# Two post-norm transformer blocks on 8 cores: Gelus of three row slots and their output rounds moved behind the last exponential, their first products moved out by VectorE, last accumulators copied in two parts, planner's tables replaced

### What is the reference?

```python
x = _layernorm(x + _L0_attn_ref(x, ...))  # 8 heads of 128, 2 latent K/V groups of 32, causal softmax
x = _layernorm(x + _L0_ffn_ref(x, L0_ffn_rhs))  # rows and weight rounded to int8, one 128x128 product
x = _layernorm(x + _L1_attn_ref(x, ...))  # 16 heads of 8, rotary, causal softmax
x = _layernorm(x + _L1_ffn_ref(x, W1, b1, W2, b2))  # ternary weights, 128 -> 512, exact Gelu, 512 -> 128
```

### What was edited?

1. The four `H` products of slots 0 to 2 and the `O` rounds of these slots become seven `late` steps. They use two of the three score banks `ps_s`, once the last `max` has left them, in place of `ps_pt`.
2. VectorE moves each `H` product (128x384) from its bank to `hT` and adds `b1`. The Gelu then works in place in `hT` (128x384, no bias), as a part `act` of ScalarE's list.
3. There is one Gelu table load in all. It needs the last exponential; the load back, both tiny activations and the earlier load are gone.
4. The fourth unit of the last group (`exp` 144 to 151) sums into the third score bank (`apart`). So `take` of the last group copies three quarters (128x384) as soon as `values` of the third unit are done, and `take_end` copies the last quarter (128x128). `F 11` has three transpositions and 12 heads, a new round `FE` has one transposition and 4 heads, and `A1 3` waits for both.
5. Each slot has its own semaphore for its output transfer, and the order of the slots at the end is free.
6. The planner's tables are replaced: `SCHED` (pool 250, sp 39, stay 13), `CHAIN`, `BONUS`, `EARLY` and `KEEP_WARM`; `WARM_UP` goes from 15 to 9. With them every engine's order can differ, from the start on.

The diff, cut to its core:

```diff
+LATE = [("H", k) for k in range(4)] + [("O", s) for s in MLP_SLOTS]
+LATE_RING = S_RING - 1
-WARM_UP = 15
+WARM_UP = 9
 KEEP_WARM = {
-    "XT3 3": 10, "A1 1": 10, "X 0": 4, "O 0": 3, "X 11": 1, "QD (1, 0, 1)": 1, "Z 3": 2,
+    "X 0": 6, "QX 0": 7, "XT3 0": 5, "SUM 0": 2, "A1 1": 2, "A1 3": 1, "F 9": 2, "WQ 1": 1, "QD (1, 0, 0)": 1,
 }
...
+    if kind == "late":
+        what, k = LATE[a[0]]
+        out = [(("late", a[0] - LATE_RING), 0)] if a[0] >= LATE_RING else []
+        return out + ([r("XT3", MLP_SLOTS[-1]), p("ternary", (0, 3)), (("max", NM - 1), 0)] if what == "H" else [p("act", FK - 1), p("ternary", (1, 3))])
+    if kind == "take_end":
+        return [(("values", VALUES_OF[LAST_E[-1]]), 0), (("take", len(GROUPS) - 1), 0)]
...
     if name == "gelu":
-        last = mlp_slots(arg)[-1]
-        return [r("XT3", last), p("ternary", (0, 3))] if arg == MLP_SLOTS[0] else [(("take", len(GROUPS) - 1), 0)]
+        return [(("freed", NE - 1), 0)]
...
+                    apart = G == len(GROUPS) - 1 and u == UNITS1 - 1
+                    if apart:
+                        acc = ps_s[(NM - 1) % S_RING]
+                        if i == 0:
+                            pe.wait_ge(s_free, NM)
...
+                elif kind == "late":
+                    what, k = LATE[a[0]]
+                    out = ps_s[(NM + a[0] % LATE_RING) % S_RING]
+                    pe.wait_ge(s_free, NM - S_RING + a[0] + 1 if a[0] < LATE_RING else NM - LATE_RING + a[0] + 1)
+                    if what == "H":
+                        pe.wait_ge(tern_done, 1)
+                        pe.wait_ge(*freed("XT3", MLP_SLOTS[-1]))
+                        src = xT3[:, MLP_SLOTS[0]:MLP_SLOTS[-1] + 1, :].rearrange("p s n -> p (s n)")
+                        last = pe.matmul(out[:, 0:P * len(MLP_SLOTS)], parts["w1"][:, P * k:P * k + P], src, start=True, stop=True)
+                    else:
+                        pe.wait_ge(tern_done, 2)
+                        for f in range(FK):
+                            pe.wait_ge(gelu_done, f + 1)
+                            last = pe.matmul(out[:, 0:D], hT[:, f, k, :], parts["w2"][:, P * f:P * f + P], start=(f == 0), stop=(f == FK - 1))
+                    last.then_inc(s_full, 1)
...
-                    act.activation(OT[:, G % 2, :], ps_acc[G % ACC_RING][:, :], ACT.Copy).then_inc(acc_free, 1)
+                    if G < len(GROUPS) - 1:
+                        act.wait_ge(pv_done, VALUES_OF[LAST_E[G]] + 1)
+                        act.activation(OT[:, G % 2, :], ps_acc[G % ACC_RING][:, :], ACT.Copy).then_inc(acc_free, 1)
+                    else:
+                        act.wait_ge(pv_done, VALUES_OF[LAST_E[G] - 2 * PAIRS] + 1)
+                        act.activation(OT[:, G % 2, 0:3 * P], ps_acc[G % ACC_RING][:, 0:3 * P], ACT.Copy).then_inc(take_done, 1)
+                elif kind == "take_end":
+                    G = len(GROUPS) - 1
+                    act.wait_ge(pv_done, VALUES_OF[LAST_E[G]] + 1)
+                    act.activation(OT[:, G % 2, 3 * P:], ps_s[(NM - 1) % S_RING][:, 3 * P:], ACT.Copy).then_inc(acc_free, 1)
...
                     load_table(GELU_SET)
-                    act.activation(table[:, :], minus_half[:, 0:1], ACT.Gelu)
-                elif a[0] == "exp_back":
-
-                    load_table(LOG_EXP_SET)
-                    act.activation(table[:, :], minus_half[:, 0:1], ACT.Exp)
+                elif a[0] == "act":
+                    k, first, last = a[1], MLP_SLOTS[0], MLP_SLOTS[-1]
+                    h = hT[:, k, first:last + 1, :].rearrange("p s n -> p (s n)")
+                    act.wait_ge(s_free, NM + k + 1)
+                    act.activation(h, h, ACT.Gelu).then_inc(gelu_done, 1)
...
+            def late(n):
+                what, k = LATE[n]
+                src = ps_s[(NM + n % LATE_RING) % S_RING]
+                dve.wait_ge(s_full, NM + n + 1)
+                if what == "H":
+                    h = hT[:, k, MLP_SLOTS[0]:MLP_SLOTS[-1] + 1, :].rearrange("p s n -> p (s n)")
+                    dve.tensor_scalar(h, src[:, 0:P * len(MLP_SLOTS)], parts["b1"][:, k:k + 1], None, ALU.add).then_inc(s_free, 1)
+                else:
+                    out_sums(k, src, s_free, (s_free, NM + n + 1))
```

More of the change, by code:

```diff
@@ L143 @@
 TAIL1 = (("round", "A1"), ("round", "Z"), ("part", "norm3"), ("round", "XT3"))
-IN_TURN = TAIL0 + TAIL1 + (("round", "O"), ("part", "norm4"))
+IN_TURN = TAIL0 + TAIL1
 MLP_SLOTS = (0, 1, 2)
@@ L255, in needs_of @@
         return out + [moved("QS", c)]
+    if kind == "late":
+        what, k = LATE[a[0]]
+        out = [(("late", a[0] - LATE_RING), 0)] if a[0] >= LATE_RING else []
+        return out + ([r("XT3", MLP_SLOTS[-1]), p("ternary", (0, 3)), (("max", NM - 1), 0)] if what == "H" else [p("act", FK - 1), p("ternary", (1, 3))])
+    if kind == "take_end":
+        return [(("values", VALUES_OF[LAST_E[-1]]), 0), (("take", len(GROUPS) - 1), 0)]
     if kind == "take":
         G = a[0]
[L258 removed]
+        last = LAST_E[G] if G < len(GROUPS) - 1 else LAST_E[G] - 2 * PAIRS
+        return [(("values", VALUES_OF[last]), 0)] + ([r("F", G - 2) if G - 2 >= NG0 else p("scale", G - 2)] if G >= 2 else [])
     name, arg = a
[L260 to L263, removed]
+    if name == "H":
+        return [r("XT3", mlp_slots(arg[0])[-1]), p("ternary", (0, 3)), p("gelu")]
+    if name == "act":
+        return [p("gelu"), (("late", arg), 0)]
     if kind == "move":
@@ L322, in engine_orders @@
     chains += [[(kind, name, s) for kind, name in TAIL1] for s in range(PAIRS)]
-    for first in sorted({mlp_first(s) for s in range(PAIRS)}):
-        back = [("part", "exp_back", first)] if first == MLP_SLOTS[0] else []
-        chains += [[("part", "gelu", first)] + [("round", "H", (first, k)) for k in range(FK)] + back + [x for s in mlp_slots(first) for x in (("round", "O", s), ("part", "norm4", s))]]
+    chains += [[("late", n) for n in range(len(LATE))], [("part", "gelu", 0)] + [("part", "act", k) for k in range(FK)]]
+    chains += [[("part", "norm4", s)] for s in MLP_SLOTS] + [[("take_end", 0), ("round", "FE", 0)]]
+    chains += [[("round", "H", (PAIRS - 1, k)) for k in range(FK)] + [("round", "O", PAIRS - 1), ("part", "norm4", PAIRS - 1)]]
     chains += [[("exp", e) for e in range(NE)], [("values", v) for v in range(NV)], [("max", m) for m in range(NM)]]
@@ L358, in queue_of @@
     def queue_of(step, n):
-        if n and step[0] == "round" and stages(step)[n][0] == "pool":
+        if n and step[0] in ("round", "late") and stages(step)[n][0] == "pool":
             return "statistics", n
@@ L370, in urgency @@
     def urgency(step, n):
-        if step[0] in ("exp", "values", "max"):
+        if step[0] in ("late", "take_end"):
+            name, of = step
+        elif step[0] in ("exp", "values", "max"):
             name = step[0]
@@ L466 @@
 NORM_OF = {"norm1": "Y", "norm2": "FF", "norm3": "Z", "norm4": "O"}
-STATS = {x[1:]: n for n, x in enumerate(x for x in ORDER["dve"] if x[0] == "round" and x[1] in NORM_OF.values())}
+STATS = {LATE[x[1]] if x[0] == "late" else x[1:]: n for n, x in enumerate(
+    x for x in ORDER["dve"] if (x[0] == "round" and x[1] in NORM_OF.values()) or (x[0] == "late" and LATE[x[1]][0] == "O"))}
 FIRST_CONST = {e: next(n for n, x in enumerate(ORDER[e]) if x[1] not in ("WQ", "K", "Q", "QD", "V", "WVO")) for e in ("pe", "dve")}
@@ L1104, in _ @@
                     last.then_inc(masked, 1)
-                elif kind == "round" and a[0] in NORM_OF.values():
-                    k = STATS[tuple(a)]
+                elif kind == "late" or (kind == "round" and a[0] in NORM_OF.values()):
+                    k = STATS[LATE[a[0]] if kind == "late" else tuple(a)]
                     tiles = 2 if a[0] in ("Y", "FF") else 1
```

85 lines of the change are left out of this document (52 added, 33 removed), and 48 rows, old and new, of tables (BONUS, EARLY).

### What does the profiler show before the change?

The page is one execution under the profiler, slowest core; times in us unless marked ns, Lnnn a source line. Parts: engine busy times, 40 slices in busy tenths (PEclk is TensorE's granted clock), DMA queues, the critical chain, the costliest instruction groups (busy, mean ns, idle before and its releaser), DMA issues.

```text
span 230.1 us, 6875 instructions; the slowest of 8 cores (226.6 to 230.1 us)
## 1 busy us (share of the span) xinstructions
PE 206.4 (90%) x2602; PEld 125.5 (55%) x2607; DVE 167.5 (73%) x565; ACT 132.3 (57%) x266; POOL 84.4 (37%) x139
## 2 busy tenths in 40 slices
PE   7988997899799999999999999899789999997782
PEld 2465853565455664854563456567345655754541
DVE  0388989599999799699879959998614999421421
ACT  2234547247457475476486545666388758898620
POOL 8800204059859328361434135233531201131321
PEclk9999999799999999999999999999999999999998
DMA  6960037421000000343230520000052000000000
GB/s 148 264 87 7 4 80 272 109 69 37 6 1 1 3 3 1 106 104 103 66 44 27 147 43 3 3 4 0 8 157 50 6 1 8 4 3 0 23 14 11
DMA packets 18288, 11.65 MB, mean 51 GB/s; under 512 B 7877, under 2 KB 17349, under 8 KB 18117
## 3 DMA queue, kind: packets, MB, share of 16 engines
q1 hardware_dynamic: 18192, 11.04, 19.4%
q0 software_dynamic: 64, 0.18, 0.5%
HBM read 6.90 MB, written 2.62 MB: 41 GB/s over the span
## 4 chain that ended last, share of the span: by engine, by line
PE 60%; DVE 13%; issue 9%; ACT 7%; POOL 5%; DMA 3%; SPq 1%; POOLq 0%; DVEq 0%; ACTq 0%
PE ps_acc L848 13%; PE ps_s L856 9%; PE ps_st L918 7%; PE ps_acc L841 5%; DVE scratch L1375 4%; PE ps_s L859 4%; PE ps_st L859 4%; ACT probs L957 4%; DMA queries<-mrow 2%; PE ps_st L856 2%; PE ps_pt L783 2%; PE ps_pt L798 2%; PE ps_pt L802 2%; POOL QZ L1084 2%; PE ps_pt L748 2%
## 5 line engine op out<-in xcount | busy, mean ns | idle before, releaser
L957 ACT ACTIVATE probs<-ps_st 128x512 f32<-128x512 f32 x152 | 85.3, 595 | 37.7 <-PE ps_st L918 25.1
L1375 DVE CUSTOM_DVE_ANT_0 scratch<-ps_s,causal 128x256 bf16<-128x256 f32 (+3 forms) x128 | 63.2, 516 | 7.4 <-PE ps_s L856 6.1
L1378 DVE TENSOR_REDUCE mx<-ps_s 128x1 f32<-128x512 f32 x64 | 43.9, 685 | 10.7 <-PE ps_s L859 9.0
L1090 POOL TENSOR_SCALAR_AFFINE_SELECT probs<-probs 128x512 f32<-128x512 f32 (+1 forms) x40 | 21.7, 549 | 70.1 <-ACT probs L957 69.4
L856 PE MATMUL ps_s<-KT,queries 96*128 96x512 f32 (+2 forms) x96 | 33.8, 405 | 2.8 <-DVE mx L1375 1.9
L918 PE MATMUL ps_st<-queries,KT 98*128 98x512 f32 x72 | 29.9, 453 | 1.2 <-DMA queries<-mrow 0.9
L841 PE MATMUL ps_acc<-probs,V 128*9 128x128 f32 x640 | 24.4, 273 | 0.7 <-ACT probs L957 0.7
L856 PEld LDWEIGHTS ps_s<-KT,queries 96*128 96x128 f32 x96 | 17.2, 190 | 12.6 <-DVE mx L1375 5.2
L848 PE MATMUL ps_acc<-probs,V 128*32 128x256 f32 (+1 forms) x320 | 22.8, 377 | 0.5 <-POOL probs L1090 0.5
L859 PE MATMUL ps_st<-QZ,KF 103*32 103x256 bf16 x472 | 22.7, 274 | 0.4
L1117 POOL TENSOR_TENSOR OT<-OT,inverse 128x256 f32<-128x256 f32 x16 | 11.4, 732 | 30.1 <-ACT inverse L1019 30.0
(11 more groups left out here) (157 smaller groups left out, 311.8 us busy)
## 6 DMA issues: line engine op xcount, KB each, us to landing
queries<-QHL SPq DMA_DIRECT2D x24, 64.0 KB, 2.7
KF<-keys SPq DMA_DIRECT2D x4, 384.0 KB, 4.0
rope<-rope_in SPq DMA_DIRECT2D x1, 1024.0 KB, 8.1
packB<-packB_in SPq DMA_DIRECT2D x1, 963.0 KB, 7.9
keys<-kq SPq DMA_DIRECT2D x4, 192.0 KB, 2.2
QZ<-own SPq DMA_DIRECT2D x8, 96.0 KB, 4.0
xT<-xT_in SPq DMA_DIRECT2D x2, 256.0 KB, 5.8
xr<-xr_in SPq DMA_DIRECT2D x1, 512.0 KB, 13.9
```

Source lines behind the costliest of these rows:

```text
L957: act.activation(probs[:, e % PROBS_RING, :], ps_st[e % ST_RING][:, :], ACT.Exp, scale=SCALE[GROUPS[E_STEPS[e][0]][0]]).then_inc(st_free, 1)
L1090: return pool.affine_select(out=view, in_=view, compare_op=ALU.is_ge, fill=0.0, base=0, pattern=[[0, heads], [1, P]], channel_multiplier=-1)
L1375: dve.tensor_tensor_reduce(out=scratch[:, m % 2, 0:w], in0=src, in1=(causal0, causal1)[l][:, 512 - w:512], scale=1.0, scalar=LOWEST, op0=A ...
L1378: dve.reduce_max(dst, src, axis=AX.X).then_inc(s_free, 1)
```

### How fast was the old version?

| | us |
|---|---|
| median of 3 runs | 234.4 |
| lowest, highest | 231.4, 245.97 |
| the profiled execution, all in all | 231.92 |
| its span (slowest core, 4), first to last instruction | 230.1 |
| spans of the other cores | 226.6 to 229.7 |
| mean granted clock of the cores | 0.984 to 0.992 |

### What was predicted before the run?

TensorE, at times VectorE, was taken to bound the first 200 us, and a chain of short dependent steps the end. 231.9 - 5.9 + 1.6 - 0.6 + 0.8 - 1.2 = 226.6, stated as 227.0 us, range 222.0 to 232.5.

### Did it help?

Faster: a run takes 3.1% less time than it did.

The changed kernel takes 226.21 us in the median (225.3 to 227.78), the kernel before beside it 234.34. The ratio is 0.9689, interval 0.9627 to 0.9751: faster. The forecast was 227.0, within 222.0 to 232.5. Two later comparisons of the same pair gave 0.98 (0.9717 to 0.9883) and 0.9685 (0.9635 to 0.9735). In some executions one die is over 1% slower than the other at a lower granted clock, or the time is over 1.5% above the fastest of the kernel: all ratios leave these out, the medians keep them.

The account below looks back on a forecast made before the run.

Parts of the forecast that it names:

- Step 1: Tail: the break of 5.6 us among the exponentials goes, so the last one ends earlier; a gain of 5.9 us.
- step 2: Around the last exponential: two of four H products stay in the stream at 0.8 each; 1.6 us returned, bounds 0 and 3.2.
- step 4: Tail: slot 3 waits behind output rounds, Gelus and norms of slots 0 to 2; costs 0.8 us, between 0 and 2.2.
- step 5: Head: nine warm-up products instead of 15 let K start earlier; gain 1.2 us, bounds 0 and 1.7.
- Step 3: Behind the last exponential: table load, then quarter copy, slot 3's division 2.5 us after it; gain 0.6, or 1.2 copy first.
- Step 6: Whole kernel: the replaced planner tables reorder every queue; taken as 0, with -3 and +5.2 us kept for the range.
- A: Whole kernel: the forecast itself holds, 223.5 to 229.5 us; chance 0.50.
- B: Whole kernel: the new order also fills stalls, 3 us more gain: 223.6, down to 220; chance 0.20.
- C: Tail: slot 3 stands behind the other slots' Gelus and late rounds; 232.9 us, slower by 1; chance 0.07.
- D: Ahead of the tail: the new order exposes a round trip, 231.8 us, or with a clock dip 233.4; chance 0.14.
- E: Behind the last exponential: the table load holds ScalarE 1.3 us longer, delaying the quarter copy; 227.9 us; chance 0.05.
- F: Tail: the break only moves and the MLP block still ends last, leaving only the head's gain; 230.7 us; chance 0.04.

Follow-up runs that it names:

- copy_late: The changed kernel with the three-quarter accumulator copy moved behind the table load, ahead of the last quarter's copy; 227.86 us, ratio 0.9726.
- warm15: The changed kernel with 15 warm-up products again instead of 9, nothing else; 226.44 us, ratio 0.9764.
- order_only: The kernel before, with the new order, warm-up of 9 and new idle products up to exponential 146, and its old tail; 231.72 us, ratio 0.9981.
- copy_first: The changed kernel with the copy of the last quarter ahead of the table load; 228.35 us, ratio 0.9811.
- tail_only: The changed kernel with the old order, warm-up and idle products up to exponential 146, and the new tail behind it; 230.53 us, ratio 0.9815.
- warm_tail: The changed kernel with four more idle TensorE products ahead of slot 3's rounds in the tail; 225.66 us, ratio 0.9682.
- warm_mid: warm_tail with seven more idle products where TensorE waits for VectorE in the middle of the first attention; 227.18 us, ratio 0.9727.

### Why was the prediction right, and where its steps missed?

The profiled span fell from 230.1 to 224.8, by 5.3, which is the 5.3 that the sum had (231.9 to 226.6). The mechanism, that the break goes and the tail becomes no longer, was right. That the sum met the span to 0.1 us was luck: against its terms steps 1 and 2 gave 0.7 more, step 4 cost 0.6 less, and step 5 gave 1.2 less. That 227.0 lies near the median of 226.21 is luck in part too, as it was reckoned from a profile of the kernel before 2.4 us below its median.

**Step 1 and step 2, the break and the H products.** They come to 5.0 together (9.4 to 4.4), where -5.9 + 1.6 = -4.3 was forecast. That the break goes was right. "Each one placed there delays T by 0.8" failed. All four went among the exponentials, not two, and by that price the gain would have been 2.7. Taking two out saved 0.6, so one costs 0.3: without them ScalarE's 0.60 for each exponential is the bound, and "TensorE is the bound before T" holds only as long as an `H` product stands there. The chain shows scores (0.22) and `H` (0.65) in turn, 0.87 for each exponential, where 0.7 and 0.8 had been charged, and 16 records of value products in the whole stretch. The `values` steps slipped behind: the last 48 records came behind the scores of the last exponential, where the step had 16. They ended at 211.07, before the load did. The step counted a cover for `H` behind T but not that value products could use it. The moves on VectorE took 0.62 each and were hidden, as bounded.

**Step 3, slot 3 behind T.** Load first, at 210.40, and the quarter copy from 211.69 to 211.97 (T + 1.3 to T + 1.6): as forecast. The division ended at T + 2.48, forecast 2.5. The side remark that copy first would gain 0.6 more is refuted: it lost 0.6 on the cores whose clock held. The bound left out what stands behind the load. That the three-quarter copy costs nothing is confirmed by `copy_late`.

**Step 4, company.** 0.8 was charged. On a core whose clock holds it is 224.8 - 212.86 - 11.7 = 0.24, as TensorE gets through the rounds (2.68) by 216.90, and the norm of slot 3, for which `XT3` waits, is ready at 216.52. On a core whose clock falls the tail takes 1.6 longer, so 1.8 in all. That lies within the bounds, but the mechanism behind the larger value was not in the step: it had TensorE's order, and kept the clock for the middle.

**Step 5, the head.** `K` at 6.63 lay in the forecast window of 6.2 to 6.9. The 1.2 us did not arrive in the time, since on the slowest core `K` and `QD` ran on at the slow pace. The term failed on the core that counts (0) and was near on the median core (0.8 to 1.3 by `warm15`). "A clock that rises later", the bound at 0, is what happened.

**Step 6, the order.** 0 was taken and 0.9981 measured. The reason given was that gains and losses cannot be read. The runs say more. Every core gains at the first max batches (14.8 to 12.8 from exponential 0 to 5), and the later start of exponential 0 (21.8 to 23.7 in `order_only`) gives most of it back. A gain from 5 to 12 (14.0 to 12.6 on the median core) remains, and the slowest core, on which the clock fell, gives it back.

**The rivals.** A held. B is only half there, on the median core and not in the time. C did not come: the late rounds ran behind `A1` and `Z` of slot 3, and only `copy_first` came near it. D's dip came, on other cores each time, at 1.6 from exponential 71 to 96 and up to 2.8 from 5 to 12, but its round trip did not: 12 to 96 took 114.0 and 114.3. E is refuted by the load of 1.28 us, followed at once. The Trainium skill, ScalarE: Activation LUTs, "What ACT_TABLE_LOAD costs", puts a drain of about 1380 ns beside the load; the trace has 0.02 us ahead of it and 0.01 behind it. F fell with T itself, 4.9 us earlier.

What stays open: why the clock falls on some cores and not on others that run the same program. TensorE had idled ahead of each fall shown here, but it idled as long on cores that were spared (core 5 in the tail, core 2 in the middle), and the same tail, with its one idle product, was spared on all eight cores of `tail_only`.

### What carries over to other kernels?

When a stall among the steps of a stream is removed, price the work that moves into the stream against the next bound, and look for what else can give way. Here two products of 0.8 us each cost 0.6 together, as without them ScalarE's 0.60 for an exponential is the bound, and value products slipped behind and ended under a table load. Put a table load where the next input is not ready yet, and ask what the first step behind it really waits for. On several cores that run one program, read every core: an edit that helps the median core brings nothing if a fall of the clock decides which core is last.

### What was unexpected of the hardware?

The granted clock falls core by core within one program: of the same 24 records in the tail, 421 ns on two or three of eight cores of the changed kernel and 275 on the rest, 1.6 us for the chain. With four more idle products ahead of them all eight cores of `warm_tail`, and of `warm_mid`, had 275. Seven in a busy stretch cost the best cores there 1.3 us, and the time shows no gain from them. And from 6 to 12 us on core 5 the row of the clock reads 1.00 while the pace of the products (2.00 us for `K` against 1.08) shows the lower one: there, durations tell the clock, and its row doesn't.
